# Adding gathered rows in PSUM on TensorE instead of with VectorE, in a graph layer bound to gathers

**Trace summary.** How to read it: one execution, slowest core, us unless ns; L and a number is a source line. 1 busy time by engine, 2 the same in 40 slices (tenths; PEclk the granted TensorE clock), 3 DMA queues, 4 the chain that set the end, 5 groups by cost and what they waited for, 6 DMA issues and landing times.

```text
span 1978.9 us, 26300 instructions
## 1 busy us (share of the span) xinstructions
PE 1456.3 (74%) x9419; PEld 1220.3 (62%) x9555; DVE 955.3 (48%) x2066; ACT 371.4 (19%) x897; POOL 1478.9 (75%) x1572
## 2 busy tenths in 40 slices
PE   5889977767767777677676777777777777777777
PEld 4778865556656666566565656666665666565665
DVE  9677644444444444444444444444444444444444
ACT  4633211111111111111111111111111111111111
POOL 6777777777777777777777777777777777777775
PEclk9999978888888888888888888888888888888787
DMA  7822222222222222222222222222222222222222
GB/s 185 242 80 77 77 66 66 67 66 66 67 66 66 66 66 67 65 78 67 67 66 66 67 77 66 66 68 66 76 67 66 67 77 66 67 66 78 66 65 55
DMA packets 135416, 149.72 MB, mean 76 GB/s; under 512 B 33936, under 2 KB 109495, under 8 KB 135283
## 3 DMA queue, kind: packets, MB, share of 16 engines
q0 software_dynamic: 50016, 101.22, 19.7%
q1 hardware_dynamic: 84703, 46.54, 8.4%
q10 hardware_dynamic: 564, 0.23, 0.1%
HBM read 131.80 MB, written 16.07 MB: 75 GB/s over the span
## 4 chain that ended last, share of the span: by engine, by line
POOL 38%; PE 22%; issue 17%; DMA 14%; DVE 8%; ACT 0%; ACTq 0%; DVEq 0%; another core or an unknown queue 0%; POOLq 0%
POOL g L397 38%; DMA g<-p_table,src_e 14%; PE bank L945 9%; DVE work L706 3%; PE bank L936 3%; PE bank L960 3%; PE bank L952 3%; PE bank L827 2%; DVE acc L725 1%; DVE g L719 1%; DVE hs L604 1%; PE bank L970 1%; DVE stats L588 1%; PE bank L928 1%; PE bank L871 0%
## 5 line engine op out<-in xcount | busy, mean ns | idle before, releaser
L397 POOL DMA_INDIRECT g<-p_table,src_e x1523 | 1439.7, 945 | 464.8 <-issue 416.7
L719 DVE TENSOR_TENSOR g<-bank,g 128x512 f32<-128x512 f32 x391 | 269.7, 690 | 901.3 <-DMA g<-p_table,src_e 890.6
L945 PE MATMUL bank<-work,g 128*128 128x128 f32 x3126 | 542.6, 326 | 0.0
L520 ACT ACTIVATE g<-g 128x512 f32<-128x512 f32 x391 | 246.1, 629 | 1487.5 <-DVE g L719 1487.5
L945 PEld LDWEIGHTS bank<-work,g 128*128 128x128 f32 x3126 | 456.4, 224 | 78.2 <-issue 75.7
L952 PE MATMUL bank<-work,ones 128*1 128x128 bf16 x1563 | 163.5, 230 | 408.0 <-DVE acc L725 407.9
L952 PEld LDWEIGHTS bank<-work,ones 128*1 128x1 bf16 x1563 | 83.4, 84 | 479.7 <-DVE acc L725 461.2
L936 PEld LDWEIGHTS bank<-work 128*128 128x128 f32 x2086 | 329.3, 225 | 17.5
L936 PE MATMUL bank<-work 128*128 128x128 f32 x2086 | 323.3, 306 | 10.3 <-issue 6.5
L706 DVE TENSOR_TENSOR work<-bank,rel_e 128x512 f32<-128x512 f32 x391 | 265.8, 680 | 0.0
L700 DVE TENSOR_SCALAR work<-bank,rows_f 128x512 f32<-128x512 f32 (+1 forms) x261 | 193.9, 743 | 53.3 <-PE bank L928 27.2
(11 more groups left out here) (89 smaller groups left out, 373.9 us busy)
## 6 DMA issues: line engine op xcount, KB each, us to landing
work<-q_table SPq DMA_DIRECT2D x391, 64.0 KB
g<-p_table,src_e POOLq DMA_INDIRECT x1523, 2.5
p_table<-g SPq DMA_DIRECT2D x12, 448.0 KB
q_table<-work SPq DMA_DIRECT2D x12, 448.0 KB
out_dram<-xs SPq DMA_DIRECT2D x5, 448.0 KB
xs<-in_x_dram SPq DMA_DIRECT2D x2, 672.0 KB
xs<-in_x_dram SPq DMA_DIRECT2D x1, 784.0 KB
acc<-in_src_dram SPq DMA_DIRECT2D x1, 768.0 KB
```

Source lines behind the costliest of these rows:

```text
L397: nc.gpsimd.indirect_dma_start(out=g[:, slot(n), j * HID:(j + 1) * HID], out_offset=None, in_=p_table, in_offset=bass.IndirectOffsetOnAxis ...
L520: nc.scalar.activation(g[:, slot(n), 0:w], g[:, slot(n), 0:w], ACT.Relu).then_inc(r_done, 1)
L719: nc.vector.tensor_tensor(rows_n, z_bank[n % 3][:, 0:w], rows_n, ALU.add).then_inc(z_done, 1)
L945: last = nc.tensor.matmul(u_bank[n % 2][:, 0:WIN], g[:, slot(n), HID * c:HID * (c + 1)], member[:, n % MEMBERS, c, :], start=c == 0, stop= ...
```

**Timings so far.**

| | before |
|---|---|
| median of 3 runs | 1979.28 us |
| profiled execution, its time | 1980.74 us |
| span in the profile | 1978.9 us |
| PE busy, matmuls | 1456.3 us (74%) |
| PEld busy | 1220.3 us (62%) |
| DVE busy | 955.3 us (48%) |
| ACT busy | 371.4 us (19%) |
| POOL busy | 1478.9 us (75%) |
| granted clock of PE, mean | 0.862 |
| chain that ended last | POOL 38%, PE 22%, issue 17%, DMA 14%, DVE 8% |

**Reference program.**

```python
h = jnp.maximum(_layernorm(x, axis=-1), 0.0)
# _L0_gnn_ref(h, W1, b1, W2, b2, src, dst), 12500 nodes of 64 features, 200000 edges, dst sorted
    e = jnp.concatenate([hid[src_idx], hid[dst_idx]], axis=1)
    m = jax.nn.relu(e @ W1 + b1) @ W2 + b2
    s = jax.ops.segment_sum(m, dst_idx, num_segments=n_nodes)
    cnt = jax.ops.segment_sum(jnp.ones((m.shape[0],), dtype=m.dtype), dst_idx, num_segments=n_nodes)
    return s / jnp.maximum(cnt, 1.0)[:, None]
x = x + ...
```

**Patch.** VectorE's `add_rows` and its write into `g` are gone. TensorE's `add_rows` follows each chunk's Q product with a product of the identity and the gathered rows into the same part of PSUM; the wait for the gather moves from VectorE's list to TensorE's. ScalarE's relu reads PSUM and writes `g`. The Q window is freed by `z_done`, and new waits keep the order that VectorE's place in the list gave.

```diff
@@ SyncE
-                        sp.wait_ge(zq_done, n - WINDOWS + 1)
+                        sp.wait_ge(z_done, n - WINDOWS + 1)
@@ ScalarE
-                nc.scalar.activation(g[:, slot(n), 0:w], g[:, slot(n), 0:w], ACT.Relu).then_inc(r_done, 1)
+                nc.scalar.activation(g[:, slot(n), 0:w], z_bank[n % 3][:, 0:w], ACT.Relu).then_inc(r_done, 1)
@@ VectorE
             def spread_of(n):
-
                 w = 128 * chunks_of(n)
+                if n >= 3:
+                    dve.wait_ge(z_done, n - 2)
                 dve.wait_ge(row_done, n + 1)
...
-                                        ALU.is_equal)
-
-            def add_rows(n):
-                w = HID * chunks_of(n)
-                rows_n = g[:, slot(n), 0:w]
-                dve.wait_ge(zq_done, n + 1)
-                if n < RAW:
-                    dve.wait_ge(raw_p_done, n + 1)
-                else:
-                    dve.wait_ge(gathered[slot(n)], rows_landed(n))
-                nc.vector.tensor_tensor(rows_n, z_bank[n % 3][:, 0:w], rows_n, ALU.add).then_inc(z_done, 1)
+                                        ALU.is_equal).then_inc(member_done, 1)
...
-                    if n < QUADS:
-                        add_rows(n)
@@ TensorE
-            def spread_q(n):
-
+            def add_rows(n):
+
+                if n >= 3:
+                    pe.wait_ge(r_done, n - 2)
                 pe.wait_ge(spread_done, n + 1)
                 pe.wait_ge(window_in[n % WINDOWS], 16 * (n // WINDOWS + 1))
                 for c in range(chunks_of(n)):
-                    last = nc.tensor.matmul(z_bank[n % 3][:, HID * c:HID * (c + 1)],
-                                            spreads[n % 3][:, 128 * c:128 * (c + 1)], qw[:, n % WINDOWS, :],
-                                            start=True, stop=True)
-                last.then_inc(zq_done, 1)
+                    nc.tensor.matmul(z_bank[n % 3][:, HID * c:HID * (c + 1)],
+                                     spreads[n % 3][:, 128 * c:128 * (c + 1)], qw[:, n % WINDOWS, :],
+                                     start=True, stop=False)
+                    if c == 0:
+                        if n < RAW:
+                            pe.wait_ge(raw_p_done, n + 1)
+                        else:
+                            pe.wait_ge(gathered[slot(n)], rows_landed(n))
+                    last = nc.tensor.matmul(z_bank[n % 3][:, HID * c:HID * (c + 1)], ident[:, :],
+                                            g[:, slot(n), HID * c:HID * (c + 1)], start=False, stop=True)
+                last.then_inc(z_done, 1)
 
             def sum_edges(n):
 
+                pe.wait_ge(member_done, n + 1)
                 pe.wait_ge(r_done, n + 1)
...
                     if n + 1 < QUADS:
-                        spread_q(n + 1)
+                        add_rows(n + 1)
```

More of the change, by code:

```diff
@@ L189, in gnn_kernel @@
         window_in = [sem(f"window_in{k}") for k in range(WINDOWS)]
-        row_done, spread_done, zq_done, z_done, r_done, u_psum, u_copied, v_psum, v_done = sems(
-            "row_done spread_done zq_done z_done r_done u_psum u_copied v_psum v_done")
+        row_done, spread_done, member_done, z_done, r_done, u_psum, u_copied, v_psum, v_done = sems(
+            "row_done spread_done member_done z_done r_done u_psum u_copied v_psum v_done")
         o_psum, most_done, inverse_done, mean_done, out_done = sems("o_psum most_done inverse_done mean_done out_done")
@@ L976, in fast @@
                 broadcast_rows(1)
-                spread_q(0)
+                add_rows(0)
                 for n in range(QUADS + 3):
```

**Estimate beforehand.** GpSimd's gathers were taken to pace the main loop at 4.99 us a quad, hiding TensorE's added work, so only the tail counted: 1979.3 + 1 = 1980.3 us, range 1977.5 to 1985.

**After the run.** The kernel needs nearly the same time, 0.16% more.

The changed kernel takes 1982.43 us, the median of 40 runs (1980.3 to 1983.77), against 1979.33 us for the kernel before, also over 40 runs (1977.13 to 1981.8). The ratio is 1.0016, 95% interval 1.0011 to 1.0021: 3.1 us slower, and within 0.2% by the median. The profiled execution took 1984.0 us with a span of 1982.2 us, 3.3 us more than the span before; it lies just above the slowest of the 40 runs.

A forecast was written before the change was run, and what follows sets the result against it.

The forecast's parts named there:

- the tail: End of the kernel: TensorE waits for the last rows ahead of older work, plus identity products; +1 to +2 us.
- What bounds the kernel: Main loop: GpSimd's four gathers take 4.99 us a quad without a gap; VectorE's saved 0.69 us takes nothing off the path.
- TensorE's added work is hidden: Main loop: eight more matmuls make 31 a quad, about 4.0 us on TensorE, still under the gathers' 4.99.
- The clock in the loop: TensorE in the loop: low-clock stretches follow idle times of about 2 us or more; added work shortens the idle time.
- The strongest rival: Loop: TensorE at low clock for about a tenth of quads, 2.2 us each over 4.99; some 2060 us; slower 0.12.
- Catching up with the gathers: Early loop, eating rows gathered ahead: 4.0 us instead of 3.0 a quad, meeting the gathers near 450 us instead of 245.
- The 0.6 us taken off for VectorE's sum: End of the kernel: VectorE's sum no longer follows the last rows, less 0.6 us.

**Why the prediction was right.**

The forecast was 1980.3 us, 1977.5 to 1985, with 85% for no change over 0.2%. Measured: 1982.43 against 1979.33 us, 0.16% slower, inside the range. The reason given for the loop held. That the end of the kernel did not push the difference over 0.2% (4.0 us) was in part luck, as told below under the tail.

**What bounds the kernel: right, and this is the main cause of the outcome.** GpSimd issues the gathers one after another at 1.25 us each, 5.0 us a quad, and all the rest of the loop fits under them, before and after. The page shows a gather at 945 ns before and 946 after, and 160 and 161 gathers in the same 200 us. With one gather in four left out, the kernel before fell from 1981.94 to 1534.81 us (one run each); in the trace the last of its 1169 gathers of the main loop starts 1459.7 us after the first, still 1.25 us each, with 61 us ahead and 12 behind. VectorE's sum of 0.69 us a quad was no part of that path: VectorE had waited 901 us for rows. Taking 206 us of busy time from it gained nothing.

**TensorE's added work is hidden: right, and so is the limit of it.** The sum was 31 matmuls a quad at 0.129 us, 4.0 us, under 5.0. Measured where TensorE was saturated, with a gather in four left out: 3.82 us, 131 quads in 500 us. With eight extra matmuls a quad and no new wait, the kernel before took 1979.93 us against 1979.32, ratio 1.0006, interval 0.9997 to 1.0015. That the work is hidden and not free shows once the gathers take only 3.75 us a quad: the changed kernel then took 1613.29 us and the kernel before 1534.81, 78.5 us or 5.1% more.

**The clock in the loop: right in direction; no size was given.** The forecast was that added work shortens the idle times behind which the clock fell to its low level. TensorE's idle time was 408 us ahead of W2 before, 1.0 us a quad, and is 274 us ahead of the identity products now, 0.7 us a quad; the granted clock went from 0.862 to 0.984. Eight more matmuls a quad without the wait brought 0.952, the wait without more work 0.875, so in the loop it was the work. The strongest rival, a TensorE that stays at 1.2 GHz for so many quads that it can't catch up (2060 us), didn't occur. The Trainium skill, "TensorE: Matmul & The Clock Gate", section "HAM oscillation — how this bites in real kernels", tells of the same thing: waits for DMA inside a loop let the array fall back to its slow clock. The traces agree in kind, 0.862 with the longer waits and 0.984 with the shorter; before the change TensorE's wait for the rows ran through VectorE.

**Catching up with the gathers: right in kind, somewhat off in size.** It was put near 450 us instead of 245. TensorE has caught up at about 380 us. The term that was off, in the main, is the 4.0 us a quad, which measures 3.82 where TensorE is saturated: it came from 116 matmuls in 15 us, 0.129 us each, but TensorE was busy for only 14.48 us of these, and a saturated stretch has 4119 in 500 us, 0.121 each.

**The tail: the mechanism was right, its sizes were not, and luck helped.** The forecast said +1 to +2 us for older work that now stands behind the wait for the last rows and for the identity products, less 0.6 us for VectorE's sum, and put +1 into the total. The traces, one of each kernel, show +2.65 us from the last gather's start to the end (13.82 to 16.47), and the medians +3.1 us. The terms:

- The wait for the last rows ahead of older work: +3.9 us, by the kernel before with this wait alone put into TensorE's list. W2 of quad 388 then starts 6.20 us after the last gather's start instead of 2.32. In the changed kernel W2 of quad 387, the edge sums of 388 and a batch of means, together 2.65 us, come after the last landing and the last rows' own products, 1.3 us. With the rows moved to the end of each of TensorE's turns, and nothing else changed, the tail fell from 16.47 to 14.44 us and the median from 1982.43 to 1980.21 us, so that move takes 2.0 us of the 3.9 back.
- The identity products: +0.67 us (6.87 against 6.20), the six of the last quad at 0.11 us each. The medians don't show this term: the wait alone took 1982.94 us (11 runs), the changed kernel 1982.43.
- The clock: -1.96 us, and the forecast left it out. The kernel before ran the stretch from W2 of 388 to the end of W2 of 390 mostly at the low clock, after 2.79 us of idle time, in 6.24 us (edge sums 2.08 us); the changed kernel took 4.28 us at the full clock (edge sums 1.16 us). It is the new order that did this and not the added work: with the wait alone it is 4.28 us, too, with the work alone 5.85 us. Had both kernels run that stretch at the same clock, the tails would differ by 4.6 us (estimate, 2.65 + 1.96), and the medians by about 5.1 us or 0.26%, which is over 0.2%.
- The 0.6 us taken off for VectorE's sum was wrong: in the kernel before, the relu behind that sum ended at 1969.15 us and TensorE came to the edge sums of these rows only at 1971.68. At the end TensorE's list is the path, not VectorE's.

The other 0.65 us between the two traces is a later last gather. The stretch from the first gather to the last is 1902.63 us before and 1903.26 after, but 1901.46 us in the changed kernel with the rows last and 1900.87 in the kernel before with eight more matmuls a quad, which both give TensorE as many matmuls as the changed kernel has, and 1901.21 with the wait alone. So this is put down to differences between executions, and not to TensorE's load; it wasn't tested by repeating one kernel's trace.

**What to carry to other kernels.**

Moving work off an engine that waits for the pace-setter gains nothing; ask whose issue rate is the pace, and compare the work per turn on each engine with it. When a wait moves into another engine's in-order list, look at what stands behind it there: in the steady loop it cost nothing here (1901.2 us from the first gather to the last with the wait alone, 1902.6 before), but at the end of the kernel what was done during the last wait is done after it. Put the waiting item last in the turn, which took about 2 us back here. Look at the clock of both tails before a difference is taken as the price of the order: it hid 2 of 4.6 us. And remember that hidden work is still there: it cost 78 us as soon as the gathers were fewer.

**What the runs showed of the hardware that was not expected.**

- More work made TensorE faster in the loop: with eight more matmuls a quad and no new wait the mean clock rose from 0.862 to 0.952, and a matmul of the edge sums is recorded with 292 ns on average instead of 326 (x3126 on the page of each). The order counts, too: the changed kernel has 0.984 and 289 ns, and with its rows last in the turn 0.991 and 288 ns, while the wait alone, with no more work, stays at 0.875 and 332 ns.
- The mean clock doesn't tell the clock of the last turns. With the wait alone (mean 0.875) they ran at the full clock in 4.28 us, behind idle times of 0.58 and 1.14 us; with the work alone (mean 0.952) they took 5.85 us, behind 3.20 us of idle time, with edge sums of 2.08 us.
- The relu is no slower from PSUM than from SBUF: 603 ns against 629 for 128x512. The Trainium skill, "Perfetto Trace Analysis", section "Optimizing Scalar/DVE Operations", gives ScalarE a smaller fixed access cost on PSUM than on SBUF; the sign agrees, with 26 ns here.
- The gathers kept their 944 to 946 ns in all five kernels with four gathers, with VectorE busy for 716 to 979 us beside them.
